# Four graph layers in one kernel: the attention layer's sums reordered, its first head interleaved tile by tile, and its last head finished by halves of the nodes

**Profile.** How to read it: one execution, slowest core, us unless ns; L and a number is a source line. 1 busy time by engine, 2 the same in 40 slices (tenths; PEclk the granted TensorE clock), 3 DMA queues, 4 the chain that set the end, 5 groups by cost and what they waited for, 6 DMA issues and landing times.

```text
span 435.8 us, 7856 instructions; the slowest of 8 cores (431.6 to 435.8 us)
## 1 busy us (share of the span) xinstructions
PE 381.5 (88%) x3058; PEld 196.2 (45%) x3058; DVE 315.1 (72%) x572; ACT 303.0 (70%) x474; POOL 164.2 (38%) x140
## 2 busy tenths in 40 slices
PE   5976899998995778999999999999997899689684
PEld 4854333333441234454444444445342465456353
DVE  3579787999946698777878787877414764784783
ACT  3566887999844388776868686868434755975883
POOL 3202688899962055444444343535300001000003
PEclk8867799999998899999999999999999999699887
DMA  5950000000000000000000000000000000000001
GB/s 127 283 120 7 1 2 0 0 0 2 0 3 1 0 0 2 2 2 2 2 2 0 2 2 2 2 2 2 1 2 1 2 2 0 2 2 2 1 2 24
DMA packets 9332, 6.56 MB, mean 15 GB/s; under 512 B 7120, under 2 KB 8272, under 8 KB 9296
## 3 DMA queue, kind: packets, MB, share of 16 engines
q1 hardware_dynamic: 9296, 6.07, 5.6%
HBM read 5.81 MB, written 0.26 MB: 14 GB/s over the span
## 4 chain that ended last, share of the span: by engine, by line
PE 49%; DVE 9%; ACT 6%; issue 3%; DVEq 0%; POOL 0%; ACTq 0%
PE bank L850 13%; PE bank L699 12%; PE bank L672 9%; PE bank L711 3%; PE bank L1469 3%; DVE l_prob L644 2%; ACT l_prob L1630 2%; ACT l_prob L1636 2%; PE bank L882 2%; PE bank L1454 2%; PE bank L867 1%; DVE l_pt L691 1%; PE bank L1428 1%; ACT l_prob L651 1%; PE bank L843 1%
## 5 line engine op out<-in xcount | busy, mean ns | idle before, releaser
L662 POOL TENSOR_SCALAR l_prob<-l_prob,l_rowinv 128x1024 f32<-128x1024 f32 x64 | 71.7, 1120 | 101.4 <-DVE l_rowinv L658 99.4
L651 ACT ACTIVATE l_prob<-l_prob,l_negmax 128x1024 f32<-128x1024 f32 x72 | 82.7, 1151 | 29.5 <-DVE l_negmax L644 29.5
L644 DVE CUSTOM_DVE_ANT_0 l_prob<-bank,mask 128x1024 f32<-128x1024 f32 x72 | 87.4, 1217 | 13.0 <-PE bank L850 11.7
L160 POOL TENSOR_TENSOR l_r<-l_r,l_ex 128x1024 f32<-128x1024 f32 x32 | 75.9, 2394 | 31.3 <-ACT l_ex L532 31.2
L691 DVE COPY l_pt<-bank 128x512 f32<-128x512 f32 x72 | 49.4, 687 | 34.6 <-PE bank L672 34.6
L672 PEld LDWEIGHTS bank<-ident,l_prob 64*128 64x128 f32 x1152 | 44.4, 138 | 53.5 <-issue 33.7
L850 PE MATMUL bank<-y,xt 64*128 64x512 f32 x256 | 62.6, 605 | 1.8 <-DVE y L995 1.0
L684 ACT ACTIVATE l_pt<-bank 128x512 f32<-128x512 f32 x72 | 42.5, 591 | 22.5 <-PE bank L672 22.3
L672 PE MATMUL bank<-ident,l_prob 64*128 64x64 f32 x1152 | 49.8, 225 | 6.8 <-DVE l_pt L691 4.8
L699 PE MATMUL bank<-l_pt,twin 128*64 128x512 f32 x224 | 52.2, 598 | 0.0
L476 DVE TENSOR_TENSOR l_u<-l_r,l_ps_d 128x1024 f32<-128x1024 f32 x32 | 39.0, 1218 | 12.0 <-PE l_ps_d L177 8.6
(11 more groups left out here) (286 smaller groups left out, 557.1 us busy)
## 6 DMA issues: line engine op xcount, KB each, us to landing
pairs<-in_adj_dram SPq DMA_DIRECT2D x4, 1024.0 KB, 15.7
l_ww<-in_L_gnn_Wh_dram SPq DMA_DIRECT2D x2, 256.0 KB, 15.8
x<-in_x_dram SPq DMA_DIRECT2D x1, 256.0 KB, 3.0
l_r<-in_L_gnn_H_dram SPq DMA_DIRECT2D x1, 256.0 KB, 4.3
l_wo<-in_L_gnn_W_out_dram SPq DMA_DIRECT2D x1, 256.0 KB, 14.5
out_dram<-x SPq DMA_DIRECT2D x1, 192.0 KB, 2.3
l_w_in<-in_L_gnn_W_dram SPq DMA_DIRECT2D x2, 32.0 KB, 2.6
l_fcw<-in_L_gnn_fcW_dram SPq DMA_DIRECT2D x2, 32.0 KB, 6.2
```

Source lines behind the costliest of these rows:

```text
L160: nc.gpsimd.tensor_tensor(r[s % 4][:], r[s % 4][:], ex[s % 2][:], ALU.add).then_inc(S["t_done"], 1)
L644: self.nc.vector.tensor_tensor_reduce(out=self.prob[i % 4][:], in0=score, in1=mask, scale=-1.0, scalar=3.0e38, op0=ALU.add, op1=ALU.min, a ...
L651: self.nc.scalar.activation(self.prob[i % 4][:], self.prob[i % 4][:], ACT.Exp, bias=self.negmax[:, c], scale=-1.0, accum_out=self.rowsum[: ...
L662: self.nc.gpsimd.tensor_scalar(self.prob[i % 4][:], self.prob[i % 4][:], self.rowinv[:, i % 4:i % 4 + 1], 1.0, ALU.mult, ALU.mult).then_in ...
```

**Old kernel.**

| what | value |
|---|---|
| median of 3 runs | 439.1 us (436.83 to 440.13) |
| the profiled execution's own time | 437.63 us |
| its span on the slowest core (core 1) | 435.8 us |
| spans of the eight cores | 431.6 to 435.8 us |
| TensorE busy, share of the span | 381.5 us, 88% |
| VectorE, ScalarE, GpSimd busy | 315.1, 303.0, 164.2 us |
| exponential of a tile (ScalarE, L651) | 1151 ns each, x72 |
| mask and peak of a tile (VectorE, L644) | 1217 ns each, x72 |
| first score of head 0 and first of the output head | 148.9 us, 332.5 us |

**Computes.**

```python
def gat_layer(x, graph, W, b):
    h = x @ W
    s = jnp.einsum('bnd,bmd->bnm', h, h) * graph
    s = jnp.where(s == 0.0, NEG_INF, s)
    a = jax.nn.softmax(s, axis=2)
    return jnp.einsum('bnm,bmd->bnd', a, h) + b
heads = jax.vmap(lambda W, b: gat_layer(flow_x, graph, W, b))(Wh, bh)      # 8 heads, 64 -> 128
cat = jnp.moveaxis(heads, 0, 2).reshape(B, N, H * D)
x = jax.nn.leaky_relu(cat, negative_slope=0.01)
out = gat_layer(x, graph, W_out, b_out)                                    # 1024 -> 64
return jax.nn.leaky_relu(out, negative_slope=0.01)
```

**Modification.** It has three parts.

First, the eight steps of a head's sum now lie wholly inside the next head: two in its second pair of tiles, three in the third, three in the fourth. Before, they were two in the third pair, three in the fourth and three in the first pair of the head after that. `post` moves from the second pair to the first, `mix` from the third to the second. ScalarE's order follows: the copy of the sum comes first in a head, and the exponential of tile 1 comes after both `leaky` of the head two back.

Second, in head 0 and for the first pair of head 1 TensorE alternates score, turn, score, turn in place of two scores, two turns, and VectorE's and ScalarE's orders follow.

Third, head 7's sum is made in two pieces of four tiles, the first begun before the turn of tile 5. Head 6's `post` and `mix` come later between them. Head 7's `mix` accumulates in PSUM on top of head 6's, by halves of the nodes, and VectorE adds each half to `hout` by itself. The output head's scores of tiles 0 to 3 need only the first half of `hd`, the copy of `hout` that serves as rows; ScalarE makes both halves of it. The turn of `hout` for the values (`om`) moves behind the output head's second score.

```diff
 def post_last(q):
-    pe.wait_ge(at.late_copied, 1 if q == 0 else 3)
+    pe.wait_ge(at.late_copied, q + 1)
...
+def mix_last(q):
+    pe.wait_ge(cat_done, 2 * LAST + q + 1)
+    nc.tensor.matmul(at.ps_post[rows_of[q], :], wo[:, LAST, :], last_cat[q][:], start=False, stop=True)\
+        .then_inc(mixed, 1)
+
+def spread_out(q):
+    if q == 0:
+        pe.wait_ge(spread, 2)
         pe.wait_ge(hout_done, LAST)
+    nc.tensor.matmul(banks[q], twice[rows_of[q]].rearrange("p c f -> p (c f)"), hout[rows_of[q], :],
+                     start=True, stop=True).then_inc(out_spread, 1)
...
 # TensorE, one head
     for i in range(0, NT, 2):
-        for k in range(2):
-            score(h, i + k, xt, y[h // 2 % 2])
-        turn(h, i - LAG)
+        apart = h == 0 or (h == 1 and i == 0)
+        score(h, i, xt, y[h // 2 % 2])
+        if apart:
+            turn(h, i - LAG)
+        score(h, i + 1, xt, y[h // 2 % 2])
+        if not apart:
+            turn(h, i - LAG)
         if i == 0 and h >= 2:
-            head_sum(h - 2, (5, 6, 7))
-        if i == 2 and h >= 2:
             post(h - 2)
...
-        if i == 4 and h >= 2:
+        if i == 2 and h >= 2:
             mix(h - 2)
-        if i == 4 and h >= 1:
-            head_sum(h - 1, (0, 1))
-        if i == 6 and h >= 1:
-            head_sum(h - 1, (2, 3, 4) if h < LAST else (2, 3, 4, 5, 6, 7))
+        if i >= 2 and h >= 1:
+            head_sum(h - 1, STEPS[i // 2])          # (), (0, 1), (2, 3, 4), (5, 6, 7)
         turn(h, i + 1 - LAG)
...
 # TensorE, behind the last head
+pe.wait_ge(at.masked, 8 * LAST + 7)
+for step in (0, 1):
+    at.pe_late_sum(pe, LAST, 0, 4, step, late_banks[0], hx_rows)
 at.pe_turn(pe, LAST, 5, ident)
-post(LAST - 1)
-pe.wait_ge(at.masked, 8 * LAST + 7)
-for step in range(4):
+for step in (2, 3):
     at.pe_late_sum(pe, LAST, 0, 4, step, late_banks[0], hx_rows)
 at.pe_turn(pe, LAST, 6, ident)
-mix(LAST - 1)
+post(LAST - 1)
 at.pe_turn(pe, LAST, 7, ident)
-for step in range(4):
-    at.pe_late_sum(pe, LAST, 4, 2, step, piece_of(late_banks[1], 4, 2), hx_rows)
 pe.wait_ge(at.masked, 8 * LAST + 8)
 post_last(0)
-for step in range(4):
-    at.pe_late_sum(pe, LAST, 6, 2, step, piece_of(at.ps_turn[0], 6, 2), hx_rows)
+for step in (0, 1):
+    at.pe_late_sum(pe, LAST, 4, 4, step, late_banks[1], hx_rows)
+mix(LAST - 1)
+for step in (2, 3):
+    at.pe_late_sum(pe, LAST, 4, 4, step, late_banks[1], hx_rows)
+mix_last(0)
 post_last(1)
-mix(LAST)
...
+spread_out(0)
+mix_last(1)
...
-pe.wait_ge(hd_ready, 2)
+pe.wait_ge(hd_ready[0], 1)
 for i in range(NT):
+    if i == TPH:
+        pe.wait_ge(hd_ready[1], 1)
     score(HEADS, i, hd, (hout, hout))
+    if i == 0:
+        spread_out(1)
+    if i == 1:
+        for k in range(TPH):
+            last = nc.tensor.transpose(at.ps_turn[0][:, k * P:(k + 1) * P], hout[:, k * P:(k + 1) * P],
+                                       ident[:])
+        last.then_inc(om_turned, 1)
     if i == 2:
         pe.wait_ge(om_ready, 1)
...
 # ScalarE, one head
-        if i == 2 or h < 2:
+        if h == 0 or i == 0:
+            if h >= 2:
+                copy_sum(h - 2)
             untie(h, i - LAG)
             at.act_exp(act, h, i)
-        else:
-            at.act_exp(act, h, i)
-            untie(h, i - LAG)
...
             untie(h, i + 1 - LAG)
             if h >= 2:
                 for q in range(2):
                     leaky(h - 2, q, banks[1 - q])
+            else:
+                at.act_exp(act, h, i + 1)
+        elif i == 2:
+            untie(h, i - LAG)
+            if h >= 2:
+                at.act_exp(act, h, i - 1)
...
+            at.act_exp(act, h, i)
             at.act_exp(act, h, i + 1)
+            untie(h, i + 1 - LAG)
...
 # VectorE and ScalarE, behind the last head
-accumulate(LAST - 1)
 at.dve_untie(dve, LAST, 7)
-accumulate(LAST)
-dve.wait_ge(out_spread, 2)
-nc.vector.tensor_copy(hd[:, halves[1]], banks[1]).then_inc(hd_ready, 1)
+for q, rows in enumerate(rows_of):
+    dve.wait_ge(mixed, LAST + q + 1)
+    dve.wait_ge(hout_done, LAST - 1)
+    nc.vector.tensor_tensor(hout[rows, :], at.ps_post[rows, :], hout[rows, :], ALU.add)\
+        .then_inc(hout_done, 1)
...
-act.wait_ge(out_spread, 1)
-copy(hd[:, halves[0]], banks[0]).then_inc(hd_ready, 1)
+for q in range(2):
+    act.wait_ge(out_spread, q + 1)
+    copy(hd[:, halves[q]], banks[q]).then_inc(hd_ready[q], 1)
 act.wait_ge(om_turned, 1)
 copy(om[:].rearrange("p k f -> p (k f)"), at.ps_turn[0][:]).then_inc(om_ready, 1)
```

More of the change, by code:

```diff
@@ L798, in layer1 @@
     LAST = HEADS - 1
+    last_cat = [y[0][q] for q in range(2)]
     LAG = 3
     PROJECT_AT = 3
+    STEPS = ((), (0, 1), (2, 3, 4), (5, 6, 7))
     ring = []
@@ L827, in layer1 @@
         sem(n) for n in ("copied", "posted", "cat_done", "mixed", "hout_done"))
-    out_spread, hd_ready, om_turned, om_ready = (
-        sem(n) for n in ("out_spread", "hd_ready", "om_turned", "om_ready"))
+    out_spread, om_turned, om_ready = (sem(n) for n in ("out_spread", "om_turned", "om_ready"))
+    hd_ready = [sem(f"hd_ready{q}") for q in range(2)]
     folded, out_sum = sem("folded"), sem("out_sum")
@@ L849, in score @@
                     q = (p + u) % 2 if u < HEADS else p
+                    if u == HEADS and i == 0:
+                        pe.wait_ge(hout_done, LAST + p)
                     last = nc.tensor.matmul(slot(u, i)[:, halves[q]], rows[part, i * P:(i + 1) * P],
@@ L878, in mix @@
                 pe.wait_ge(cat_done, 2 * h + 2)
-                if h == LAST:
+                for q, rows in enumerate(rows_of):
+                    last = nc.tensor.matmul(at.ps_post[rows, :], wo[:, h, :], cat[q][:], start=True, stop=h < LAST - 1)
+                last.then_inc(mixed, 1)
+            def mix_last(q):
[5 more added lines that the diff above has]
+                    pe.wait_ge(spread, 2)
                     pe.wait_ge(hout_done, LAST)
-                for q, rows in enumerate(rows_of):
-                    last = nc.tensor.matmul(at.ps_post[rows, :], wo[:, h, :], cat[q][:], start=True, stop=True)
-                last.then_inc(mixed, 1)
+                nc.tensor.matmul(banks[q], twice[rows_of[q]].rearrange("p c f -> p (c f)"), hout[rows_of[q], :],
+                                 start=True, stop=True).then_inc(out_spread, 1)
             def turn(h, i):
@@ L925, in _ @@
                 unit(h)
+            pe.wait_ge(at.masked, 8 * LAST + 7)
+            for step in (0, 1):
+                at.pe_late_sum(pe, LAST, 0, 4, step, late_banks[0], hx_rows)
             at.pe_turn(pe, LAST, 5, ident)
-            post(LAST - 1)
-            pe.wait_ge(at.masked, 8 * LAST + 7)
-            for step in range(4):
+            for step in (2, 3):
                 at.pe_late_sum(pe, LAST, 0, 4, step, late_banks[0], hx_rows)
             at.pe_turn(pe, LAST, 6, ident)
-            mix(LAST - 1)
+            post(LAST - 1)
             at.pe_turn(pe, LAST, 7, ident)
-            for step in range(4):
-                at.pe_late_sum(pe, LAST, 4, 2, step, piece_of(late_banks[1], 4, 2), hx_rows)
             pe.wait_ge(at.masked, 8 * LAST + 8)
             post_last(0)
-            for step in range(4):
-                at.pe_late_sum(pe, LAST, 6, 2, step, piece_of(at.ps_turn[0], 6, 2), hx_rows)
-            post_last(1)
-            mix(LAST)
[L943 to L950, removed]
+            for step in (0, 1):
[4 more added lines that the diff above has]
+            mix_last(0)
+            post_last(1)
+            spread_out(0)
+            mix_last(1)
             def fold_out(n, to):
                 first, count = PIECES[n]
-                pe.wait_ge(at.late_copied, 3 + n + 1)
+                pe.wait_ge(at.late_copied, 2 + n + 1)
                 for i in range(count):
@@ L1009, in untie, with invert @@
                     at.dve_untie(dve, h - 1, NT + i)
+            def invert(h, i):
+                if i >= 0:
+                    at.dve_invert(dve, h, i)
+                elif h >= 1:
+                    at.dve_invert(dve, h - 1, NT + i)
             def unit(h):
@@ L1013, in unit @@
                     at.dve_mask_add(dve, h, i, mask[:, i, :], slot(h, i)[:])
-                    untie(h, i - LAG)
-                    if i >= 1:
-                        at.dve_invert(dve, h, i - 1)
[L1017 to L1025, removed]
+                    if h == 0 or (h == 1 and i == 0):
+                        invert(h, i - 1)
+                        untie(h, i - LAG)
+                        at.dve_mask_add(dve, h, i + 1, mask[:, i + 1, :], slot(h, i + 1)[:])
+                        at.dve_invert(dve, h, i)
+                    elif i == 2:
+                        untie(h, i - LAG)
+                        at.dve_mask_add(dve, h, i + 1, mask[:, i + 1, :], slot(h, i + 1)[:])
+                        at.dve_invert(dve, h, i - 1)
+                        if h % 2 == 1 and h < LAST:
+                            pair = (h + 1) // 2
```

(46 more changed lines are left out.)

**Effect.** New time over old: 0.9954, so close to no change.

The kernel after takes 436.62 us (median of 20 runs), the kernel before 438.34 us in 20 runs. The ratio is 0.9954 with a 95% interval of 0.9935 to 0.9972: by the ratio 2.0 us faster, between 1.2 and 2.8 (the two medians differ by 1.7). One of the 20 runs of after, 468.26 us, was a slow run at a lower granted clock and is left out of the ratio. The profiled execution of after took 435.85 us, its span on the slowest core (core 7) is 434.0 us, and the spans of the eight cores lie between 430.6 and 434.0 us.

The account below looks back on a forecast made before the run. TensorE was taken to bound heads 2 to 7, and a chain between engines what follows head 7's last pair. Tail -6.9, output head +1 and head 1 net +0.4 gave -5.5 us: 433.6 us, range 430.0 to 438.0.

Parts of the forecast that it names:

- Heads 0 and 1: First two heads: three moved sum steps cost head 1 some 1 to 1.5 us, tile-by-tile order returns 0.5 to 1; net +0.4.
- Heads 2 to 6: Middle heads: TensorE bounds them and its work per head only moves, so they should keep their length.
- The danger that the prediction named: Heads 2 to 7: ScalarE's new order exposes one exponential of 1.15 us per head; 6.9 us come back, time 440.5 us.
- The tail: Last pair's first score to output head's first score: TensorE's queue of 20.5 us plus half a microsecond of waits; 6.9 us shorter.
- The products: In TensorE's queue behind the last pair's first score: six or so products of 0.5 to 1.1 us, some 5.5 us.
- The output head: ScalarE makes both halves of hd and om ahead of the output head's first exponential, putting back about 1 us.

**Why the prediction was wrong.**

The prediction was 5.5 us faster (433.6 us, with 430.0 to 438.0 as its range); measured were 2.0 us faster by the ratio of the runs (medians 436.62 and 438.34 us, 95% interval 1.2 to 2.8 us). The time lies in the range and the direction was right, but the gain is less than half of the one forecast. The terms, by the starts of the mask rows, one per tile:

- **The main cause of the outcome is in the stretch behind the last head, which got 5.1 us shorter (43.06 to 37.93 us), and in what other stretches gave back, 2.5 us net.** Of the 5.1 us, half is no saving but moved work: three steps of head 6's sum left for head 1. With only the order inside the heads changed, that stretch fell by 2.5 us; with only the tail changed, by 2.6 us. Of these 2.6, the larger pieces of the last head's sum bring 0.8 and the halves of the nodes 1.8.
- **Heads 0 and 1: the net was right.** The forecast was that the three extra steps of the sum cost head 1 some 1 to 1.5 us, and that tile-by-tile order gives back 0.5 to 1, net +0.4. Measured were -0.65 in head 0 and +1.05 in head 1, net +0.40 us. No run parts the two effects inside head 1.
- **Heads 2 to 6: off by 0.7 us.** The forecast left them as they were, since TensorE bounds them and its work does not change. Even heads are 0.08 us longer and odd heads 0.24, together 0.7 us. TensorE is still full, but the order of its products is not free. In odd heads the projection (the product that makes the next two heads' input) starts 0.8 us after the turn ahead of it and just when VectorE's mask is done; before, the product behind that turn started after 0.49 us. To put the mixing product there instead took that wait away and shortened the head by 0.03 us only, as the projection then started 1.01 us after the mixing product, where a step of the sum starts after 0.91: the wait is the largest part of the growth, and this other order costs about as much. In even heads the mixing product and the two steps of the sum behind it take 0.04 and 0.05 us longer than before; why, the runs don't show. The danger that the prediction named, one exponential of 1.15 us exposed in every head, did not come.
- **The tail: the term that was mis-sized, -6.9 forecast, -5.1 measured.** The forecast counted TensorE's queue from the last pair's first score to the output head's first score, as 20.5 us and half a microsecond of waits; measured were 21.8. The sum's two pieces (7.2 us for 7.3), the turns (1.8 for 2.1) and the pair (5.7 for 5.6) were right. The products were not: they were put at six or so of 0.5 to 1.1 us, some 5.5 us, and are seven that follow each other at 0.86 to 1.07 us, 7.0 us together. The low end of 0.5 us, which stands in no row of before, takes a product done for half of the nodes as half a product; the mixing product of one half takes 1.02 to 1.07 us, where that of the pair takes 1.03 to 1.08.
- **In the same term, the end was put at the wrong place.** The forecast stopped at the first score's start. The next step, VectorE's first mask, needs both halves of that score, and one of them needs the second half of `hout`. So the mask came 2.15 us after the score's start, where it was 1.32 before: 0.8 us more. From the end of the sum's last piece the bound is in the main not TensorE's queue but a chain of copy, weight product, leaky relu, mixing product, addition, second half of the score: with the first half's mixing product cut from 1.02 to 0.28 us, the mask came 0.08 us earlier. The queue still has a part in it: the second half's mixing product starts 0.26 us after the leaky relu ends, behind the product that spreads the first half of `hout`, where before it started after 0.05 us.
- **The output head: +1.0 forecast, +1.39 measured, and the mechanism named makes half of it.** ScalarE's copies stand ahead of its first exponential, as forecast. With that exponential ahead of the copy of the values, the output head took 14.89 us in place of 15.59 (14.20 before), and the kernel 434.84 us. The other half, 0.7 us, was not forecast. As the rows read, TensorE makes the second half's spread and the turn of the values between the first scores, and VectorE waits 0.48 us for the second.
- Altogether, working by halves of the nodes was worth little. With whole nodes again behind the last head, the first mask came 1.84 us later and the output head took 1.16 us less, so the halves gain 0.7 us by the masks; the kernel took 436.07 us, where the change has 436.62, and the runs don't tell these apart.
- One gain was not in the forecast. In the old tail TensorE idles for 0.78 and 0.88 us near its end, and on one of eight cores of the kernel before the granted clock then fell to 0.50 (from 330 to 332 us) and the stretch took 1.3 us longer; with only the heads' order changed this happened on three of eight. With the new tail it happened on none of the 48 cores that were profiled. What that brings in the time of the slowest core was not measured apart.

The Trainium skill ("TensorE: Matmul & The Clock Gate", Part 3, on packing small matmuls by row and column tiles) says that matmuls on different tiles of the array run at the same time. By that rule a pair of half-sized products takes about as long as one of them, and the trace agrees, with 1.03 us for the pair and 1.02 us for one.

**What to carry to other kernels.**

Before a step is split to start the next one early, ask what the next step's first consumer needs: if it needs both parts, the split moves only the start. On TensorE a split costs a product more (1.02 to 1.12 us here) wherever the two parts ran side by side in the array, unless the product falls into a wait, so count each part at the full price and then look whether it lies in a wait. What is moved out of the last stage into an earlier one that is already full there is paid for there: book it in both places, and book too what the first tiles of the next stage must now wait for.

**What the runs showed of the hardware.**

A product whose output or contraction takes 64 of the array's 128 columns or rows costs as much alone as with its twin: the mixing product of one half 1.02 to 1.07 us, of both 1.03 to 1.08 us; the spread of one half 1.02 to 1.12 us, of both 1.13 us. Behind a turn (64 rows, 128 columns of the array), a product of the same shape started 0.49 to 0.55 us after the turn's start, one over 128 rows after 0.58 to 0.65 us, and a projection (64 rows, 64 columns) that waited for nothing after 0.64 us. Behind a mixing product, a step of the sum, of its own shape, started after 0.86 to 0.95 us, a product or turn over 64 rows after 1.01 us. The Trainium skill ("TensorEngine Tiling (Array Packing)", Key Properties) says that a change of tiling mode drains the engine. Those tenths of a microsecond agree with it; no run here measured a drain by itself.

TensorE's clock fell behind idle times of under a microsecond, but not on every core. In the tail of the kernel before, idle times of 0.78 and 0.88 us were followed by a granted clock of 0.50 on core 5 and of 1.00 on core 1; where it fell, the spread of both halves took 1.59 us in place of 1.13, and the tail 1.3 us more.
